# Extra operations of a fused attention and quantised-linear layer put in other slots of its loop

## What was changed

Only the tables of places change, and the place of one load. Every engine executes the same operations on the same data. The y rows that TensorE turns are copied out of PSUM by ScalarE (`y_copy`) after the last piece of the values; the turn stands at `y` in `MISC`.

```diff
-        MISC = [((0, 2), "q"), ((0, 3), "max"), ((0, 8), "y"), ((1, 1), "y_back"), ((1, 2), "max"), ((1, 3), "project"),
-                ((1, 4), "k"), ((2, 3), "max"), ((2, 7), "v"), ((3, 1), "xd_last"), ((3, 3), "max"),
-                ((3, 4), "linear_last"), ((3, 5), "xd"), ((3, 6), "y"), ((3, 8), "linear")]
-
-        ACT_AT = {"xd_last": (3, 2), "half_ulp_last": (2, 2),
-                  "weights": (3, 8), "q_swap": [(0, 2), (0, 3)], "k_swap": [(1, 5), (1, 6)], "y_copy": [(3, 5), (0, 7)],
-                  "y_back": (1, 1), "q_hi": (0, 8), "q_mid": (1, 2), "k_hi": (2, 3), "k_mid": (3, 4),
-                  "xd": (3, 6), "half_ulp": (2, 5), "norm1": [(1, 9), (2, 0), (2, 1), (2, 2)],
-                  "norm2": [(0, 5), (0, 6), (0, 9), (1, 0)]}
-        DVE_AT = {"quantize_last": [(2, 0), (2, 2)], "norm_last": (3, 7),
-                  "weights": [(1, 4), (2, 6), (3, 2)], "y_norm": [(3, 7), (0, 9)],
-                  "stats2": (0, 1), "moments2": (0, 2), "q_cos": (0, 4), "shift2": (0, 5),
-                  "add1": (1, 4), "stats1": (1, 5), "moments1": (1, 6), "k_cos": (2, 1), "shift1": (1, 8),
-                  "block_scales": (2, 3), "binades": (2, 7), "values": (2, 8), "add2": (3, 9)}
-        POOL_AT = {"bias2_last": (3, 1), "bias1_last": (3, 7), "deviation_last": (3, 6),
-                   "deviation2": (0, 3), "q_sin": (0, 4), "q_sum": (0, 6), "bias1": (0, 1), "q_rest": (0, 9), "q_lo": (1, 3),
-                   "deviation1": (1, 6), "k_sin": (1, 7), "k_sum": (2, 1), "over_scales": (2, 4),
-                   "k_rest": (3, 3), "k_lo": (3, 6), "step_down": (2, 6),
-                   "round_add": (2, 8), "round_sub": (2, 8), "dequantize": (3, 0), "bias2": (3, 2)}
-
-        A, B1, C1, D1, E1 = [(0, 0, 2)], [(0, 2, 4)], [(1, 1, 3)], [(1, 3, 4), (3, 3, 4)], [(2, 2, 4)]
-        VALUES_AT = ({0: A, 1: B1, 4: C1, 5: D1, 6: E1}, {5: A, 6: B1, 7: C1, 8: D1, 9: E1},
-                     {0: A, 1: B1, 4: C1, 5: D1, 6: E1}, {0: A, 1: B1, 2: C1, 3: D1, 4: E1})
+        MISC = [((0, 0), "q"), ((0, 3), "max"), ((0, 8), "y"), ((1, 1), "y_back"), ((1, 3), "project"), ((1, 4), "k"),
+                ((1, 5), "max"), ((2, 2), "max"), ((2, 9), "v"), ((3, 1), "max"), ((3, 3), "xd_last"), ((3, 5), "linear_last"),
+                ((3, 6), "xd"), ((3, 7), "y"), ((3, 8), "linear")]
+
+        ACT_AT = {"xd_last": (3, 3), "half_ulp_last": (2, 3), "weights": (3, 9), "q_swap": [(0, 0), (0, 4)], "k_swap": [(1, 4), (1, 6)], "y_copy": [(3, 5), (0, 6)],
+                  "y_back": (1, 1), "q_hi": (0, 9), "q_mid": (1, 3), "k_hi": (2, 4), "k_mid": (3, 1), "xd": (3, 7),
+                  "half_ulp": (2, 7), "norm1": [(1, 7), (1, 9), (2, 0), (2, 1)], "norm2": [(0, 7), (1, 2), (1, 3), (1, 6)]}
+        DVE_AT = {"quantize_last": [(2, 4), (3, 1)], "norm_last": (3, 9), "weights": [(0, 9), (2, 1), (2, 7)], "y_norm": [(3, 7), (0, 8)], "stats2": (0, 1), "moments2": (0, 2),
+                  "q_cos": (0, 5), "shift2": (0, 6), "add1": (1, 3), "stats1": (1, 3), "moments1": (1, 4), "k_cos": (1, 7),
+                  "shift1": (1, 7), "block_scales": (2, 3), "binades": (2, 9), "values": (3, 1), "add2": (3, 8)}
+        POOL_AT = {"bias2_last": (2, 2), "bias1_last": (2, 9), "deviation_last": (3, 7), "deviation2": (0, 3), "q_sin": (0, 5), "q_sum": (0, 6),
+                  "bias1": (0, 7), "q_rest": (0, 8), "q_lo": (1, 2), "deviation1": (0, 9), "k_sin": (1, 4), "k_sum": (2, 1),
+                  "over_scales": (2, 3), "k_rest": (2, 4), "k_lo": (3, 1), "step_down": (2, 4), "round_add": (2, 9), "round_sub": (2, 9),
+                  "dequantize": (2, 9), "bias2": (3, 2)}
+
+        VALUES_AT = ({0: [(0, 0, 2)], 2: [(0, 2, 4)], 3: [(1, 1, 3)], 4: [(1, 3, 4), (3, 3, 4)], 6: [(2, 2, 4)]},
+                     {5: [(0, 0, 2)], 6: [(0, 2, 4)], 7: [(1, 1, 3)], 8: [(1, 3, 4), (3, 3, 4)], 9: [(2, 2, 4)]},
+                     {1: [(0, 0, 2)], 2: [(0, 2, 4)], 3: [(1, 1, 3)], 5: [(1, 3, 4), (3, 3, 4)], 7: [(2, 2, 4)]},
+                     {0: [(0, 0, 2)], 1: [(0, 2, 4)], 2: [(1, 1, 3)], 4: [(1, 3, 4), (3, 3, 4)], 5: [(2, 2, 4)]})
...
-            return not is_at(b, B - 2, B - 1)
+            return not is_at(b, B - 2, B - 1, B)
...
-                if has_front(b) and not is_at(b, 0):
-                    load_x(sp, b + 2, par, misc_use(b - 1, "v"))
...
+                if has_front(b + 1):
+                    load_x(sp, b + 3, 1 - par, misc_use(b, "v"))
                 if has_front(b):
                     write_parts(sp, b + 2, 1)
```

## What the kernel has to compute

```python
def attn(x):                                   # x (8, 512, 128), 16 heads of 8
    q, k, v = proj(wq, bq), proj(wk, bk), proj(wv, bv)
    q, k = _apply_rope(q, cos, sin), _apply_rope(k, cos, sin)
    att = jnp.einsum('bhtd,bhsd->bhts', q, k) * (1.0 / np.sqrt(D))
    att = jnp.where(causal, att, NEG_BIG)
    att = jax.nn.softmax(att, axis=-1)
    y = jnp.einsum('bhts,bhsd->bhtd', att, v)
    return jnp.einsum('btc,oc->bto', y.transpose(0, 2, 1, 3).reshape(B, T, C), wp) + bp

def ffn(x):
    xq, xs = _mx_quantize(x)                   # blocks of 32: nearest of the FP6 E2M3 grid, scale max|.|/7.5
    wq, ws = _mx_quantize(weight)
    return (xq * xs) @ (wq * ws).T + bias

x = _layernorm(x + attn(x))
x = _layernorm(x + ffn(x))
```

## The kernel as it stood

| what | before |
|---|---|
| median of 3 runs (lowest to highest) | 414.42 us (410.79 to 417.59) |
| profiled execution, its own time | 412.21 us |
| its span | 410.5 us |
| TensorE matmuls busy | 366.2 us (89%) |
| VectorE busy | 329.5 us (80%) |
| ScalarE busy | 275.8 us (67%) |
| GpSimd busy | 242.7 us (59%) |
| granted TensorE clock, mean | 0.989 |

### Profiler output for the unedited kernel

How to read it: one execution, slowest core, us unless ns; L and a number is a source line. 1 busy time by engine, 2 the same in 40 slices (tenths; PEclk the granted TensorE clock), 3 DMA queues, 4 the chain that set the end, 5 groups by cost and what they waited for, 6 DMA issues and landing times.

```text
span 410.5 us, 9095 instructions
## 1 busy us (share of the span) xinstructions
PE 366.2 (89%) x3330; PEld 191.8 (47%) x3330; DVE 329.5 (80%) x827; ACT 275.8 (67%) x528; POOL 242.7 (59%) x321
## 2 busy tenths in 40 slices
PE   6898998989978998989988998989988999898753
PEld 1354454454544555454544555454545455543422
DVE  4899988788877896978877796978877898885675
ACT  2678866578568776688568776688577666857421
POOL 6497634547947577656947577656953384434431
PEclk9999999999999999999999999999999999999995
DMA  7346910832055400923065401823064100010000
GB/s 244 119 117 196 208 39 22 198 81 69 1 161 101 130 4 22 208 68 98 2 170 92 130 2 35 199 64 99 1 150 86 56 1 3 3 54 1 27 1 26
DMA packets 27160, 33.74 MB, mean 82 GB/s; under 512 B 3120, under 2 KB 24272, under 8 KB 25744
## 3 DMA queue, kind: packets, MB, share of 16 engines
q1 hardware_dynamic: 26108, 32.25, 30.6%
q10 hardware_dynamic: 1008, 0.92, 0.7%
HBM read 17.96 MB, written 14.68 MB: 80 GB/s over the span
## 4 chain that ended last, share of the span: by engine, by line
PE 53%; DVE 17%; POOL 10%; ACT 10%; issue 5%; DMA 4%; SPq 1%; POOLq 0%; ACTq 0%; DVEq 0%
PE val_ps L658 14%; PE max_ps L616 13%; PE exp_ps L637 9%; DVE rowmax L1127 6%; PE misc L577 4%; PE max_ps L619 4%; ACT prob L939 3%; PE misc L570 3%; DMA xT<-xT 2%; PE misc L584 2%; ACT rot_b L911 2%; POOL rot_b L530 2%; POOL prob L1497 2%; POOL rnd L562 2%; ACT y_raw L945 1%
## 5 line engine op out<-in xcount | busy, mean ns | idle before, releaser
L1127 DVE TENSOR_REDUCE rowmax<-max_ps 128x1 f32<-128x384 f32 (+2 forms) x448 | 218.3, 530 | 52.1 <-PE max_ps L619 50.3
L939 ACT ACTIVATE prob<-exp_ps 128x512 f32<-128x512 f32 x320 | 187.0, 594 | 80.2 <-PE exp_ps L637 79.4
L1497 POOL TENSOR_SCALAR_AFFINE_SELECT prob<-prob 128x512 f32<-128x512 f32 (+1 forms) x160 | 88.2, 551 | 121.0 <-ACT prob L939 120.4
L616 PE MATMUL max_ps<-ks,qs 128*128 128x384 bf16 (+3 forms) x512 | 123.2, 303 | 5.0 <-DVE rowmax L1127 3.8
L637 PE MATMUL exp_ps<-qs,ks 128*128 128x128 bf16 (+3 forms) x512 | 121.4, 300 | 4.2 <-ACT prob L939 4.2
L658 PE MATMUL val_ps<-prob,val 128*32 128x256 f32 (+1 forms) x1488 | 99.2, 354 | 0.0
L619 PE MATMUL max_ps<-causal_bf,ident_bf 128*128 128x256 bf16 (+1 forms) x320 | 80.4, 251 | 0.0
L616 PEld LDWEIGHTS max_ps<-ks,qs 128*128 128x128 bf16 x512 | 41.2, 97 | 73.2 <-issue 53.6
L637 PEld LDWEIGHTS exp_ps<-qs,ks 128*128 128x128 bf16 x512 | 48.9, 98 | 29.2 <-ACT prob L939 9.4
L658 PEld LDWEIGHTS val_ps<-prob,val 128*32 128x32 f32 x1488 | 31.2, 108 | 35.6 <-issue 34.2
L619 PEld LDWEIGHTS max_ps<-causal_bf,ident_bf 128*128 128x128 bf16 x320 | 31.3, 98 | 13.4 <-issue 2.0
(11 more groups left out here) (162 smaller groups left out, 380.0 us busy)
## 6 DMA issues: line engine op xcount, KB each, us to landing
qs<-q_parts SPq DMA_DIRECT2D x14, 384.0 KB
ks<-k_parts SPq DMA_DIRECT2D x14, 384.0 KB, 6.3
q_parts<-part SPq DMA_DIRECT2D x8, 384.0 KB, 2.6
k_parts<-part SPq DMA_DIRECT2D x8, 384.0 KB, 2.6
q_parts<-part SPq DMA_DIRECT2D x8, 256.0 KB, 3.0
k_parts<-part SPq DMA_DIRECT2D x8, 256.0 KB, 3.0
x_res<-x SPq DMA_DIRECT2D x8, 256.0 KB, 3.3
xT<-xT SPq DMA_DIRECT2D x7, 256.0 KB, 3.2
```

The costliest lines, as they stand in the source:

```text
L616: nc.tensor.matmul(bank[:, at:at + width], qs[par][:, p, i * P:width], ks[par][:, s, p, 0:width], start=at == 0, stop=False, skip_group_ch ...
L939: nc.scalar.activation(prob[g % 2][:, k, :], exp_ps[k % 2][:, :], ACT.Exp, scale=EXP_SCALE).then_inc(exp_done, 1)
L1127: return V.tensor_reduce(to, scores, X, ALU.max)
L1497: G.affine_select(out=at, in_=at, compare_op=ALU.is_ge, fill=0.0, base=0, pattern=pattern, channel_multiplier=-1).then_inc(masked, 1)
```

## Forecast, written ahead of the run

TensorE was taken to bound the steady part. From 414.4 us the sum took 10 for the copy of y, 1 for `y_norm` and 1 for `k_rest`, and added 5 for VectorE's and GpSimd's stops: 407 us, range 397 to 416.

## Timing with the edit

New time over old: 0.947, so faster.

The kernel after took 390.35 us (median of 4 runs, 390.02 to 391.06), the kernel before 413.07 us beside it (410.79 to 417.59): a ratio of 0.947 (95% interval 0.9413 to 0.9527). It is 22.7 us faster, and its runs lie within 1.1 us of each other where those of before spread over 6.8 us (a fourth run, of 411.72 us, has joined the three of the first table). Medians are over all runs, ratios and their intervals leave out runs more than 1.5% above the fastest of the same kernel. The profiled execution took 390.07 us, its span is 388.3 us.

The account below looks back on a forecast made before the run.

Parts of the forecast that it names:

- ScalarE's copy of y earlier: TensorE's 15 waits for ScalarE's copy of y before its turn, 14.5 us in all: two thirds, about 10 us, counted back.
- GpSimd's `k_rest` ahead of the rounding: On GpSimd: should end most of ScalarE's 6.9 us of waiting for `k_rest`, of which perhaps 1 us reaches TensorE.
- VectorE's and GpSimd's stops (+5): VectorE normalising y and adding the first residual in TensorE's slot, GpSimd early at `deviation1` and `step_down`: 5 us lost.
- earlier `y_norm` (-1): Normalising y earlier should save about 1 us of the 3.2 us that TensorE waits for y_tok.
- some 3 us a sequence: In 44.00 us of mid-kernel TensorE's matmuls are busy 40.78; only its standing still can shrink, some 3 us a sequence.
- The lead of the copy of y: One slot more, about 1.1 us, between copy and turn should close most waits for y, the longest 1.3 us.
- The rival, GpSimd's masks too late, 421 us: Masks delay value pieces 1 us twice in each of seven sequences: 14 us more, about 421; any slower result given 0.10.

## Afterwards

### Why the prediction was wrong

The prediction was 407 us with a range of 397 to 416, and the measured time is 390.35 us against 413.07. The direction was right, the size was a third: a fall of 7 us was forecast and one of 22.7 us came.

**Main cause of the outcome.** Two waits of TensorE went at once: the one for ScalarE's copy of y and the one for the load of x, which SyncE used to issue behind the writing of the k parts (a write that waits for `k_lo`, GpSimd's last step on k). Either alone held a sequence near the 46.14 us of before: it took 45.74 us with the load alone moved, and 45.29 to 48.92 us, depending on when x landed, with the copy alone made early. In the kernel before, moving the load alone gave 2.4 us (410.19), making the copy one slot earlier alone gave 1.1 us and no clear difference (412.47), and both together gave 15.4 us (397.21), about two thirds of the whole. With the copy early and the load not moved, TensorE's waits for y vanished and 12.1 us of waiting for x took their place.

**The steps that failed.** The sum of the prediction had four terms. Beside them stands what the edits gave in the kernel before, each made on top of the one above it, and in the last row what is left to the kernel after (a difference across two sets of runs):

| term | forecast, us | measured, us |
|---|---|---|
| the load of x ahead of the k parts | none | -2.4 |
| ScalarE's copy of y earlier | -10 | -13.0 |
| GpSimd's `k_rest` ahead of the rounding (measured with the second norm moved) | -1 | -2.9 |
| all other moves: VectorE's and GpSimd's stops (+5), earlier `y_norm` (-1) | +4 | -4.0 |

The step with the largest miss is "I charge 5 us", for VectorE's and GpSimd's early stops. The moves that it stands for, with `y_norm` and the rest, gave 4.0 us in place of a loss of 4. Next comes "I count back two thirds of 14.5, about 10 us, as other waits take the rest". This term was sized by a rule of thumb: with the load out of the way 13.0 of the 14.5 us came back (a sequence fell from 45.74 to 43.70 us as waits of 1.33 and 0.96 us went), and with the load in the way almost none. The sum had no term for the load at all, although the diff moves it and the trace showed x landing at 259.8 us and its projection starting then, 0.18 us late. The prediction took y as the only limit of the sequence, and the second one, a few tenths of a us behind it, decided what the first was worth. That the term for y came within 3 us was luck, as it rests on x coming earlier, which the prediction did not count.

**The ceiling of "some 3 us a sequence".** The prediction held that only TensorE's standing still could shrink, and read 44 us as one sequence. A sequence of before took 46.14 us, so a slot lasts 1.15 us and not 1.1, and the gain was 3.64 us a sequence: the idle time fell by 2.39 us, from 3.31 to 0.92, and the time counted as busy by 1.25, for the same matmuls.

**The charge of 5 us for VectorE and GpSimd.** No such loss was seen. VectorE does stand in the slot in which TensorE makes y and the first residual, but its waiting for scores fell from 50.3 to 31.5 us, and TensorE's matmuls wait 4.7 us for its row maxima, against 3.8 before. TensorE's whole idle time in a mid-kernel sequence of the kernel after is 0.92 us. The prediction named VectorE's slack and then charged 5 us all the same. These moves were not run by themselves, so a smaller loss that other moves outweigh is not excluded.

**The 1 us each for `y_norm` and `k_rest`.** TensorE's 3.2 us of waits for the normalised y and ScalarE's 6.9 us of waits for `k_rest` are gone in the kernel after. Moving `k_rest` ahead of the rounding and the second norm behind the copy gave 2.9 us (397.21 to 394.36) once y and x were both early; the share of each of the two moves was not measured. The part of `y_norm` was not run by itself.

**The lead of the copy of y.** The forecast that an earlier copy closes TensorE's waits for y was right, but the lead is not the only guard. In the kernel after, with the copy put back by one slot, TensorE waits 7.2 us for y, half of before, and the time rises by 2.8 us, to 393.18 (about 1 us by its ratio to the kernel before): other moves of the change keep ScalarE free ahead of the copy. In the kernel before, these moves alone (`k_rest` and the second norm) brought the waits for y from 14.5 to 7.1 us.

**The rival, GpSimd's masks too late, 421 us.** The prediction feared that masks behind GpSimd's early stops would hold up the products with the values. It did not come about. GpSimd stands early, 22.6 us for variances from VectorE, and the masks behind it still come in time: weight loads of the value pieces wait 5.7 us in 24 places (1.5 us in 6 before), 0.3 us at most, and no wait of their matmuls for GpSimd shows.

**What stays open.** With the load, the copy, `k_rest` and the second norm the kernel before comes to 394.36 us, 4.0 us above after; these were not divided among the other moves. The kernel after with both the load and the copy put back was not tried. With the load alone put back it takes 393.86 us, with the copy alone 393.18: x is made early in two ways, as the k parts are also written earlier, and y too, as ScalarE is also kept free.

### What to carry to other kernels

Before a wait is priced, look for the next limit behind it: here an input that landed just as it was read, with 0.18 us of idle time, took over nearly all of a gain made ahead of it. SyncE's list of DMA issues is worked through in order like the list of any engine, so a load that depends on nothing late belongs ahead of a store that waits for a late result. Moving one load ahead of one store raised what the earlier copy of y gave from 1.1 us, not clear of noise, to 13.0. The Trainium skill, page "DMA: Bandwidth & Descriptors", section "Rules for kernel authors", says to issue a DMA early and wait for it late. A wide spread of the runs can be a hint of such a limit: 410.79 to 417.59 before, 409.20 to 410.83 with the load alone moved.

### What the runs showed of the hardware

In the kernel before with the copy of y alone made earlier, five loads of x of 256 KB, issued right behind the writing of the k parts, took 3.1 to 6.1 us from issue to landing in one execution. With the load alone moved ahead of that writing, five took 2.6 to 4.2. Why two of the first five took over 5 us is not shown. The first of these kernels shows a second price of a late landing. Its TensorE stood 3.94 us for x, up to 77.97 us, and then ran slower. Each line below has a window and its length in us, the busy time and count of PE, PEld, DVE, ACT and POOL, then the granted clock, the DMA share and GB/s:

```profile
60.00:77.90 17.90, 12.69 (x126) 6.40 (x125) 13.16 (x30) 10.08 (x19) 7.28 (x11) 1.00 0.39 99
78.70:82.10 3.40, 3.40 (x18) 1.15 (x16) 1.47 (x4) 2.38 (x5) 0.62 (x2) 0.50 0.05 12
82.10:120.00 37.90, 36.94 (x370) 21.07 (x367) 31.75 (x78) 27.83 (x54) 26.88 (x33) 1.00 0.20 51
```

For 3.4 us the granted clock was 0.50, the lower of the two levels (1.2 GHz of 2.4), and a matmul of scores with 512 columns took 0.63 us in place of 0.38. The Trainium skill, page "TensorE: Matmul & The Clock Gate", section "HAM oscillation — how this bites in real kernels", describes waits for DMA that throttle the clock again; this stretch agrees. In the same execution the clock was 0.50 again from 263.0 to 266.4 us, as TensorE stood 3.58 us for another x; around a stop of 2.05 us for x, from 122 to 130 us, it stayed 1.00.

The kernel after has such a stretch too, without one long stop. In sequence 0, the first, with no stop over 1.00 us ahead of them, TensorE stood 1.44 us for ScalarE and, one matmul later, 1.24 us for VectorE, and then ran at half clock:

```profile
43.66 0.39 PE L633 MATMUL exp_ps<-qs,ks 128*128 128x512 bf16 x1 [1.44 <-ACT prob L935]
45.29 0.39 PE L612 MATMUL max_ps<-ks,qs 128*128 128x512 bf16 x1 [1.24 <-DVE rowmax L1123]
```

```profile
45.80:49.20 3.40, 3.40 (x11) 1.70 (x11) 1.89 (x5) 2.04 (x4) 1.51 (x2) 0.50 0.82 128
```

This lies in the sequence that is 3.2 us longer in after than before (43.16 for 39.98). Both kernels made from after, with the copy or the load put back, have such a stretch in that sequence, and none made from before has one there. How much of the 3.2 us the clock took, and how much the two stops, was not measured.
